# Queries and keys parked in DRAM in the order of the stacks, read back by 48 partitions at a time

### Which function is being tuned?

```python
def _L0_attn_ref(hidden_states, wq, wk, wv, wo, bern_u):
    Q, K, V = (proj(wq), proj(wk), proj(wv))          # (B, 16 heads, T, 16)
    Q = Q * cos + _rotate_half(Q) * sin
    K = K * cos + _rotate_half(K) * sin
    cam = (kidx < sb) | (kidx >= T - rb)              # sb 51, rb 256 of T 512
    scores = jnp.einsum('bhqd,bhkd->bhqk', Q, K) / np.sqrt(hd).astype(np.float32)
    scores = jnp.where(cam[None, None, None, :], scores, neg)
    probs = jax.nn.softmax(scores, axis=-1)
    ...
def _L1_attn_ref(x, wq, bq, wk, bk, wv, bv, wo, bo):
    q = (x @ wq.T + bq).reshape(B, S, H, Hd).transpose(0, 2, 1, 3)
    k = (x @ wk.T + bk).reshape(B, S, H, Hd).transpose(0, 2, 1, 3)
    scores = jnp.einsum('bhqd,bhkd->bhqk', q, k) / jnp.sqrt(jnp.asarray(Hd, x.dtype))
    ...
x = L0_attn_hidden_states
x = _layernorm(x + _L0_attn_ref(x, ...))
x = _layernorm(x + _L0_ffn_ref(x, ...))
x = _layernorm(x + _L1_attn_ref(x, ...))
x = _layernorm(x + _L1_ffn_ref(x, ...))
```

### What was edited?

Each projection's columns are put in another order, by copying the weights of queries and keys on ScalarE once they are loaded (pair_columns): head 2p+o then sits so that the row of the projection is o, dimension, p. The tables that go with these rows (rope, hmask, bqk) are loaded in the same order, each by four strided transfers. The parked tensor now has a slot for each of the three segments of a stack, so the part that is needed twice is written twice (a broadcast source), and each transfer covers the 64 partitions of one o. Reading a stack then takes one transfer for each o and operand: 48 partitions with four heads side by side, four transfers a half where there were twelve. The loads at the start are regrouped on more semaphores. Loads of the second layer's weights go the same way in the mixture stage.

```diff
@@ -222,12 +222,14 @@
             qs.append(place(f"qs{i}", [P, H // 2, T], f32r))
             ks.append(place(f"ks{i}", [P, H // 2, T], f32r))
         probs = place("probs", [P, P_RING, T], f32)
+        w0_raw = place("w0_raw", [P, 4, KD, D], f32, at=top[0] - 4 * P_RING * T)
         v_aug = [place(f"v_aug{i}", [P, NT, H, 32], f32) for i in range(2)]
 
         done_at = top[0]
         st_hi = [place(f"st_hi{i}", [P, T], f32r) for i in range(2)]
         st_lo = [place(f"st_lo{i}", [P, T], f32r) for i in range(2)]
         roped = [place(f"roped{i}", [P, T], f32) for i in range(4)]
+        w1_raw = place("w1_raw", [P, 2, KD, D], f32, at=top[0] - 4 * 4 * T)
         rot = place("rot", [P, 2, T], f32)
         tail_at = top[0]
         heads_t = [place(f"heads_t{i}", [P, T], f32) for i in range(2)]
@@ -304,7 +306,7 @@
         assert top[0] <= done_at
 
 
-        park = nc.dram_tensor("park", (2, 2, 2, D, T), f32).ap()
+        park = nc.dram_tensor("park", (2, 2, 2, 2, 3, P // 2, T), f32).ap()
         park_m = nc.dram_tensor("park_m", (2, 2, 8, T), f32).ap()
         park_c = nc.dram_tensor("park_c", (B, E_N, T), f32).ap()
 
@@ -317,6 +319,7 @@
 
         ld_x = [sem(f"ld_x{b}") for b in range(B)]
         ld_w0, ld_w1, ld_nat, ld_rest = sem("ld_w0"), sem("ld_w1"), sem("ld_nat"), sem("ld_rest")
+        ld_rope, ld_gate, w_paired = sem("ld_rope"), sem("ld_gate"), sem("w_paired")
         pool_chain = sem("pool_chain")
         dve_chain = sem("dve_chain")
         var_ready, rstd_ready, ln_done = sem("var_ready"), sem("rstd_ready"), sem("ln_done")
@@ -363,7 +366,7 @@
             return L
 
         L0, L1 = layer(0, 3), layer(1, 4)
-        STACK_N = 12
+        STACK_N = 4
         STACK_SET, V_SET = [2, 5], [3, 6]
 
         def read(L, u):
@@ -372,7 +375,7 @@
 
         def parked(L, c):
 
-            return L.parked[c % 2], (64 if L.rope and c % 2 else 32) * (c // 2 + 1)
+            return L.parked[c % 2], (128 if L.rope and c % 2 else 64) * (c // 2 + 1)
 
         moe = Phase()
         moe.t_ready = sem("moe_t_ready")
@@ -422,7 +425,7 @@
         logit_b = [bank[4]] * (B - 1) + [side_b]
         spread_b = [bank[2], bank[3], bank[2], side_b]
 
-        MOE_SPLIT, MOE_LOGITS, MOE_CHOOSE, MOE_SPREAD, MOE_PARK = 3, 5, 6, 8, 12
+        MOE_SPLIT, MOE_LOGITS, MOE_CHOOSE, MOE_SPREAD, MOE_PARK, MOE_PAIR = 3, 5, 6, 8, 12, 24
         FFN_SPLIT = 10
         block = ctx.enter_context(nc.Block())
 
@@ -433,12 +436,17 @@
                 sp.dma_start(x_t[:, :, b * T:(b + 1) * T],
                              x_t_d[:, b * T:(b + 1) * T].rearrange("(k p) t -> p k t", p=P)).then_inc(ld_x[b], 16)
                 if b == 0:
-                    sp.dma_start(w0[:], w0_d).then_inc(ld_w0, 16)
-                    for dst, src in ((rope, rope_d), (hmask, hmask_d), (bmask, bmask_d), (tailm, tail_d), (bern, bern_d),
-                                     (ident, ident_d)):
-                        sp.dma_start(dst[:], src).then_inc(ld_w0, 16)
+                    sp.dma_start(w0_raw[:], w0_d[:, 0:4]).then_inc(ld_w0, 16)
+                    for p in range(4):
+                        sp.dma_start(rope[p:P:4], rope_d[32 * p:32 * p + 32]).then_inc(ld_rope, 16)
+                    sp.dma_start(w0[:, 4:6], w0_d[:, 4:6]).then_inc(ld_gate, 16)
+                if b == 1:
+                    for p in range(4):
+                        sp.dma_start(hmask[p:P:4], hmask_d[32 * p:32 * p + 32]).then_inc(ld_gate, 16)
+                    for dst, src in ((bmask, bmask_d), (tailm, tail_d), (bern, bern_d), (ident, ident_d)):
+                        sp.dma_start(dst[:], src).then_inc(ld_gate, 16)
             sp.dma_start(x_nat[:], x_nat_d.rearrange("(n p) d -> p n d", p=P)).then_inc(ld_nat, 16)
-            for dst, src in ((wr, wr_d), (bqk, bqk_d), (gsc, gsc_d), (usc, usc_d), (iota, iota_d)):
+            for dst, src in ((wr, wr_d), (gsc, gsc_d), (usc, usc_d), (iota, iota_d)):
                 sp.dma_start(dst[:], src).then_inc(ld_rest, 16)
             sp.dma_start(alpha[:], alpha_d.partition_broadcast(P)).then_inc(ld_rest, 16)
 
@@ -479,24 +487,25 @@
                             sp.wait_ge(L.stacked[half], 16 * STACK_N * (b - 1))
                         sp.wait_ge(L.split_done, c + 1)
                         cuts = [(L.col_at[0], 0, SB), (EV, EV, RB)] if L.rope and which else [(0, 0, T)]
-                        for i, part in enumerate((st_hi, st_lo)):
-                            for to, at, n in cuts:
-                                sp.dma_start(park[b % 2, i, which, half * P:(half + 1) * P, to:to + n],
-                                             part[c % 2][:, at:at + n].bitcast(f32)).then_inc(L.parked[c % 2], 16)
+                        for part, first, end, by in ((st_hi, 0, 2 - which, 2 - which), (st_lo, 1 + which, 1 + which, 1)):
+                            copies = (end - first) // by + 1
+                            for o in range(2):
+                                for to, at, n in cuts:
+                                    rows = part[c % 2][o * P // 2:(o + 1) * P // 2, None, at:at + n].bitcast(f32)
+                                    sp.dma_start(park[b % 2, which, half, o, first:end + 1:by, :, to:to + n].rearrange("s m t -> m s t"),
+                                                 rows.to_broadcast([P // 2, copies, n])).then_inc(L.parked[c % 2], 16)
                     if kind == "stack":
                         for which in range(2):
                             sp.wait_ge(*parked(L, 4 * b + 2 * j + which))
                         if b >= 2:
                             sp.wait_ge(L.score_ready, 4 * L.rounds * (b - 2) + 2 * L.rounds * (j + 1))
                         sp.wait_ge(L.init, STACK_SET[b % 2])
-                        for which, (stacks, order) in enumerate(((qs, (0, 1, 0)), (ks, (0, 0, 1)))):
-                            for seg, i in enumerate(order):
-                                heads = park[b % 2, i, which, j * P:(j + 1) * P, :].rearrange("(p o r) t -> o r p t", o=2, r=HD)
-                                for odd in range(2):
-                                    at = 64 * odd + HD * seg
-                                    first = L.col_at[0] if which else 0
-                                    sp.dma_start(stacks[b % 2][at:at + HD, 4 * j:4 * j + 4, first:].bitcast(f32),
-                                                 heads[odd][:, :, first:]).then_inc(L.stacked[j], 16)
+                        for which, stacks in enumerate((qs, ks)):
+                            first = L.col_at[0] if which else 0
+                            for o in range(2):
+                                rows = park[b % 2, which, j, o].rearrange("s (r p) t -> (s r) p t", p=4)
+                                sp.dma_start(stacks[b % 2][64 * o:64 * o + 3 * HD, 4 * j:4 * j + 4, first:].bitcast(f32),
+                                             rows[:, :, first:]).then_inc(L.stacked[j], 16)
                     if kind == "shift":
                         sp.wait_ge(*read(L, L.use[kind, b, j]))
                         sp.dma_start(park_m[b % 2, j], nm_t[j][:].bitcast(f32)).then_inc(L.shift_parked, 16)
@@ -515,9 +524,12 @@
                 widen(u)
                 if u == MOE_PARK:
                     sp.wait_ge(ln_done, B)
-                    sp.dma_start(w1[:], w1_d).then_inc(ld_w1, 16)
+                    sp.dma_start(w1_raw[:], w1_d[:, 0:2]).then_inc(ld_w1, 16)
+                    sp.dma_start(w1[:, 2:4], w1_d[:, 2:4]).then_inc(ld_w1, 16)
                     for dst, src in ((bv, bv_d), (bo, bo_d), (dsc, dsc_d)):
                         sp.dma_start(dst[:], src.partition_broadcast(P)).then_inc(ld_w1, 16)
+                    for p in range(4):
+                        sp.dma_start(bqk[p:P:4], bqk_d[32 * p:32 * p + 32]).then_inc(ld_w1, 16)
                 if u % (B * G_CH) == B * G_CH - 1 and u // (B * G_CH) + 2 < GROUPS:
                     n = u // (B * G_CH) + 2
                     sp.wait_ge(moe.w_lo, n - 1)
@@ -618,6 +630,12 @@
                 act.wait_ge(moe.ct_ready, blk + 1)
                 nc.scalar.activation(c_t[blk % 3][:], spread_b[blk][0:E_N, :], ACT.Copy).then_inc(moe.ct_done, 1)
 
+            def pair_columns(to, raw, i):
+
+                act_in = raw[:, i].rearrange("q k (c p u) -> q (k c) u p", c=2, p=4)
+                nc.scalar.activation(to[:, i].rearrange("q k (c u p) -> q (k c) u p", c=2, p=4), act_in, ACT.Copy) \
+                    .then_inc(w_paired, 1)
+
             def attention(L):
                 for kind, b, j in L.plan:
                     step = (kind, b, j)
@@ -700,9 +718,16 @@
                             act.wait_ge(L.misc_ready, u + 1)
                             nc.scalar.activation(o_t[:, c, :], misc_b[u % 2][:], ACT.Copy).then_inc(L.misc_read[u % 2], 1)
 
+            act.wait_ge(ld_w0, 16)
+            for i in range(4):
+                pair_columns(w0, w0_raw, i)
             attention(L0)
             units = GROUPS * B * G_CH
```

(21 more changed lines are left out.)

### What did one profiled run look like?

How to read it: one execution, slowest core, us unless ns; L and a number is a source line. 1 busy time by engine, 2 the same in 40 slices (tenths; PEclk the granted TensorE clock), 3 DMA queues, 4 the chain that set the end, 5 groups by cost and what they waited for, 6 DMA issues and landing times.

```text
span 1344.7 us, 16280 instructions
## 1 busy us (share of the span) xinstructions
PE 1170.6 (87%) x5872; PEld 753.0 (56%) x5872; DVE 820.4 (61%) x1674; ACT 479.6 (36%) x866; POOL 179.1 (13%) x121
## 2 busy tenths in 40 slices
PE   5589898989867899999999998669798989899996
PEld 2243343435436788888888887433343333268885
DVE  3465576575857666665765656466677778545444
ACT  0014454545422322222222222104465757742221
POOL 5411131121013000110110100410000000010000
PEclk9678998989558999999999999757899989999999
DMA  6631323331012332223223121073525253000000
GB/s 217 100 60 31 67 52 64 49 64 37 1 40 65 103 88 97 92 64 98 87 64 102 61 63 34 32 125 61 98 56 96 56 94 113 2 0 17 8 9 31
DMA packets 51601, 87.35 MB, mean 65 GB/s; under 512 B 11169, under 2 KB 20929, under 8 KB 50113
## 3 DMA queue, kind: packets, MB, share of 16 engines
q1 hardware_dynamic: 51520, 86.32, 26.8%
HBM read 68.57 MB, written 17.72 MB: 64 GB/s over the span
## 4 chain that ended last, share of the span: by engine, by line
PE 68%; DVE 15%; DMA 5%; ACT 3%; issue 3%; POOL 3%; SPq 2%; DVEq 0%; POOLq 0%; ACTq 0%
PE bank L1277 23%; PE bank L1286 13%; PE bank L1239 8%; PE bank L1224 8%; PE bank L1164 6%; DVE mx L966 4%; DMA ks<-park 3%; PE bank L1205 3%; SPq L498 2%; PE bank L1189 2%; PE bank L1249 1%; ACT probs L675 1%; PE bank L1268 1%; PE bank L1111 1%; DMA park<-st_lo 1%
## 5 line engine op out<-in xcount | busy, mean ns | idle before, releaser
L966 DVE TENSOR_REDUCE mx<-bank 128x1 f32<-128x307 f32 (+1 forms) x512 | 270.5, 575 | 94.9 <-PE bank L1205 93.0
L675 ACT ACTIVATE probs<-bank 128x512 f32<-128x512 f32 (+1 forms) x448 | 247.9, 593 | 193.6 <-PE bank L1224 191.0
L1205 PE MATMUL bank<-ks,qs 48*128 48x308 f32 (+1 forms) x512 | 203.5, 481 | 50.8 <-DMA ks<-park 29.9
L1224 PE MATMUL bank<-qs,ks 64*128 64x512 f32 (+1 forms) x448 | 189.9, 493 | 18.3 <-ACT probs L675 18.1
L1224 PEld LDWEIGHTS bank<-qs,ks 64*128 64x128 f32 (+1 forms) x448 | 74.5, 186 | 187.5 <-ACT probs L675 132.7
L1277 PE MATMUL bank<-x_th,m_hi 128*128 128x512 f32 x384 | 152.8, 398 | 6.6 <-DVE prod L1031 6.6
L716 ACT ACTIVATE silu<-bank 128x512 f32<-128x512 f32 x96 | 57.4, 598 | 282.6 <-PE bank L1277 282.5
L1277 PE MATMUL bank<-x_th,m_lo 128*128 128x512 f32 x384 | 152.2, 396 | 0.0
L1277 PE MATMUL bank<-x_tl,m_hi 128*128 128x512 f32 x384 | 150.8, 393 | 0.0
L1205 PEld LDWEIGHTS bank<-ks,qs 48*128 48x128 f32 x512 | 92.0, 206 | 96.4 <-DVE mx L966 50.3
L1031 DVE TENSOR_TENSOR prod<-bank,silu 128x512 f32<-128x512 f32 x96 | 66.2, 690 | 123.0 <-PE bank L1277 122.9
(11 more groups left out here) (166 smaller groups left out, 1672.6 us busy)
## 6 DMA issues: line engine op xcount, KB each, us to landing
qs<-park SPq DMA_DIRECT2D x96, 128.0 KB, 4.4
c_wide<-park_c SPq DMA_DIRECT2D x64, 192.0 KB, 2.8
m_raw<-in_moe SPq DMA_DIRECT2D x8, 1152.0 KB, 6.6
c_wide<-park_c SPq DMA_DIRECT2D x64, 128.0 KB, 2.9
park<-st_hi SPq DMA_DIRECT2D x24, 256.0 KB, 2.0
park<-st_lo SPq DMA_DIRECT2D x24, 256.0 KB, 2.3
ks<-park SPq DMA_DIRECT2D x48, 128.0 KB, 7.6
c_wide<-park_c SPq DMA_DIRECT2D x64, 64.0 KB, 2.7
```

The costliest lines, as they stand in the source:

```text
L675: nc.scalar.activation(probs[0:n, s % P_RING, :], score_b[s % SCORE_N][0:n, :], ACT.Exp, scale=HD ** -0.5).then_inc(L.exp_done, 1)
L966: V.reduce_max(mx[:, par, qt, h:h + 1], max_b[n % MAX_N][:, first:], AX).then_inc(L.max_done, 1)
L1205: mm(max_b[n % MAX_N][:, first:], qs[b % 2][rows, h // 2, qt * P:(qt + 1) * P], ks[b % 2][rows, h // 2, first:], start=True, stop=True).th ...
L1224: mm(score_b[s % SCORE_N][0:n, :], ks[b % 2][rows, h // 2, at:at + n], qs[b % 2][rows, h // 2, :], start=True, stop=True).then_inc(L.score ...
```

### What were the times without the change?

| | before |
|---|---|
| time, median of 3 runs | 1344.91 us (1341.66 to 1345.73) |
| time of the profiled execution | 1346.5 us |
| span of the profiled execution | 1344.7 us |
| TensorE matmul busy | 1170.6 us (87%) |
| VectorE busy | 820.4 us (61%) |
| ScalarE busy | 479.6 us (36%) |
| GpSimd busy | 179.1 us (13%) |
| mean granted TensorE clock | 0.911 |
| chain that ended last, by engine | PE 68%, DVE 15%, DMA 5%, ACT 3%, issue 3%, POOL 3%, SPq 2% |
| share of the chain of DMA ks<-park | 3% |

### Faster or slower?

Run time went up by 0.76%.

| | before | changed |
|---|---|---|
| time, median of 20 runs each | 1343.16 us (1325.19 to 1347.71) | 1350.53 us (1343.65 to 1357.15) |
| ratio to before, 95% interval | 1 | 1.0076 [1.0056, 1.0096] |
| span of the profiled execution | 1344.7 us | 1346.2 us |
| TensorE's waits for DMA ks<-park | 29.9 us, 6 times | 32.8 us, 8 times |

What follows compares the result with a forecast made beforehand. The prediction took TensorE to bound the attention layers except in six waits for late key stacks, 29.9 us in all. About 3.5 us won a wait, about 19 us over six, gave 1326 us, range 1314 to 1341.

Steps and rivals of the forecast that it cites:

- TensorE stands still where a stack lands late: Two attention layers: TensorE waits for late key stacks six times, 29.9 us in all, the ceiling of the gain.
- The reads fall from 13.7 us to between 6 and 11 us: Second layer's first stack: four reads for twelve, 8 KB pieces for 2 KB, take 6 to 11 us, not 13.7.
- The reads move at between 173 GB/s: Stack reads: 4.1 to 9 us of moving 1.5 MB, estimated from 173 GB/s there and 381 GB/s at the start.
- Parking costs about 1.2 us more for its bytes and 1 to 2 us for up to four more issues: Ahead of a stack's reads: half as many parked bytes again, about 1.2 us; up to four more issues, 1 to 2 us.
- Net 2 to 5 us won at each of six waits: Waits for keys, both attention layers: each shrinks by 2 to 5 us, near 3.5, about 19 us over six.
- Copies of weights and loads at the start cost nothing: Kernel start: four ScalarE copies, about 0.61 us each, hidden by the first projection's 14.5 us wait for x; counted as nothing.
- The strongest way to the other side: Stack waits: reads stay at 173 GB/s, parking doubles, each wait grows about 1 us, time 1350 us; slower had chance 0.08.

### Why was the prediction wrong?

The changed kernel was forecast at 1326 us and took 1350.5 us, 0.76% [0.56%, 0.96%] more than before by the ratio of runs. The step that failed is the time of the reads: they were to fall from 13.7 us to between 6 and 11 us and took 12.1 us. The parking ahead of them cost what was forecast, and that was as much as the reads won.

The main cause of the slower kernel: the change parks every part in two transfers of 64 partitions where one of 128 stood. SyncE issues in order, so these issues stand ahead of the reads of the stacks. From the keys' first parking issue to the first read it took 5.0 us in place of 2.8 in the second layer and 6.7 in place of 3.7 in the first. With the change kept, and only the parking put in transfers of 128 partitions (rows of the projection ordered to allow it), the kernel took 1332.9 us, 0.9939 [0.9904, 0.9973] of before. With the kernel before, and only its parking cut in halves, it took 1365.0 us, 1.0177 [1.0131, 1.0223] of before. The net loss lies in the first layer, where a half's keys need eight parking issues in place of four: in the profiled executions the stretch of its attention took 8.3 us longer, that of the second layer's 1.3 us less.

Step by step:

- *TensorE stands still where a stack lands late, 29.9 us in all, and that is what can be won.* Right. When the reads covered 128 partitions at once, these waits fell to 12.8 us and the time to 1326.0 us, 0.9908 [0.9875, 0.9942] of before.
- *The reads fall from 13.7 us to between 6 and 11 us, since pieces of 8 KB move faster than pieces of 2 KB.* This step failed. At that stack they took 12.1 us, and 10.4 to 12.1 us over the second layer's four exposed stacks. With long pieces alone and twelve reads of 16 partitions the rate was 138 GB/s against 131 before, the engines full in both; with 48 partitions it was 157, with 128 it was 425. So the rate went with the partitions of one transfer, not with its pieces.
- The Trainium skill, "SBUF — State Buffer", section "Door 1: The DMA port swizzle (why `[64,N]` ≈ `[32,N]`)", says that a transfer's rate depends on how many of SBUF's 16 ports its partitions reach, and that partitions 0 to 63 reach no more of them than 0 to 31. The trace agrees in direction, with 131, 157 and 425 GB/s for 16, 48 and 128 partitions; no run here sets 64 partitions of a read against 32.
- *The reads move at between 173 GB/s, seen at that stack, and 381 GB/s, seen at the start where most bytes come in longer pieces.* Both rows were misread. At the start all large loads cover 128 partitions, and 4.2 of their 6.5 MB are two forms of x, in pieces of 2 KB and 1 KB; from 16 to 20 us, when pieces of 1 KB were nearly all that still landed, the rate was 338 GB/s. In the other row the reads moved at 136 GB/s, and only its end, where the next parking on 128 partitions follows, at 310 GB/s. At 131 GB/s the same bytes take 12 us.
- *Parking costs about 1.2 us more for its bytes and 1 to 2 us for up to four more issues.* The sum, 2.2 to 3.2 us, was close: 2.2 us in the second layer, about 3 us in the first. Its parts were less so. One more copy parked by the kernel before, in the same number of transfers, cost 0.7 us a stack and 0.31% [0.01%, 0.61%] of the time. The rest was issue, as most issues of 64 partitions take about 0.6 us and there are twice as many: the keys' last parking issue started 2.1 us after their first in place of 0.4 in the second layer, and 4.5 in place of 1.3 in the first.
- *Net 2 to 5 us won at each of six waits, 3.5 in the middle, 19 us over six.* This failed with the reads, and the sum was too high by its own terms: 13.7 less 6 to 11 less 2.2 to 3.2 lies between 0.5 us lost and 5.5 us won, with about 2.5 in the middle. The reads won about 2 us, the parking took it back, and the net of one stack of sequence 1 was 0.1 us won in the second layer and 1.0 us lost in the first. Two further stacks of the first layer became late as well, for which the forecast had no term: eight waits where there were six, 32.8 us where there were 29.9.
- *Copies of weights and loads at the start cost nothing.* Right: with the order of columns and its copies alone the time was 1.0017 [0.9984, 1.0049] of before. The four copies at the start took 4.1 us, about 1.0 us each in place of 0.61, and were done at 12.1 us, before TensorE's wait for x ended at 14.6 us.
- *The strongest way to the other side: reads stay at 173 GB/s and the parking doubles, 1350 us.* That is nearly what happened, with a chance of 0.08 on slower. The reads moved at 157 GB/s, and the parking nearly doubled through its issues, not through small pieces. That its 1350 us was met is partly luck: it took six waits to grow by 1 us each, and the waits grew by 2.9 us in all.

The Trainium skill, "DMA: Bandwidth & Descriptors", section "Rules for kernel authors", holds that two transfers to disjoint halves of the partitions serialise, and that one of 128 partitions should be used. The kernel before with its parking cut in halves agrees that nothing is won by it; here the loss, 1.77%, showed in the issues, and whether the halves serialise no run here shows.

What stays open: why an issue of 64 partitions takes longer than one of 128, and why a read's rate follows its partitions. The times of single stacks and stretches are of one execution each. Parking by 128 partitions and reading by 128 partitions were not tried together.

### What carries over to other kernels?

Before a round trip through DRAM is rearranged to save reads, count the issues ahead of the first read on the same queue: here doubling the parking transfers alone cost 22 us, while cutting the reads from twelve to four, with the parking kept in whole transfers, won 10 us. Take the rate for a new transfer from a row with as many partitions; a faster row with all 128 says nothing of one that covers 48. Look also at what else moves in such a row: one of 173 GB/s was 136 GB/s of reads until other transfers followed them. Where a layout leaves partitions unused inside the range, filling them so that one transfer covers all 128 can be faster even with a third more bytes.

### What did the runs show of the hardware?

- The rate of reads from DRAM into SBUF with full DMA engines: 131 GB/s for transfers of 16 partitions in pieces of 2 KB, 138 GB/s for the same in pieces of 8 KB, 157 GB/s for 48 partitions, 425 GB/s for 128. A full share of the DMA engines is therefore no sign that bytes are the limit.
- A parking issue that covers 64 partitions mostly keeps SyncE for 0.60 us, with or without a dimension of size one (in the kernel before cut in halves the first of a row 0.45 us); one that covers 128 mostly for 0.32 to 0.47 us, even with a broadcast source and twice the bytes. Reads on 16 or 48 partitions were mostly issued in 0.30 to 0.43 us, and in about 0.6 us for the first layer's keys in the changed order of columns, so it is not simply that fewer partitions take longer; what makes an issue long is not settled by these runs.
- The halves cost in the issue, not in the landing: in the second layer, from the start of the last parking issue to the first read, the changed kernel took 3.0 us with transfers of 64 partitions and 3.1 us with transfers of 128, the same bytes in both.
